# Moving work between the engines of a linear-attention kernel: LayerNorm in another form, double-buffered y, and a later silu split

## The edit

- Both layer norms on POOL go from (x - mean) * rstd to x * rstd + (-mean * rstd). The negated mean is a small DVE operation, and the product nmr is a small POOL operation, for each sequence and each norm.
- y and its statistics have two buffers.
- xhat of the first sequence and yhat of the last are computed by DVE alone (before, one tile each by DVE and POOL).
- PE's transposes of yhat stand behind those of xhat.
- The rows of bias of the first weight fold are taken from behind the wait for coef and put before it.
- silu: half_h moves behind copy_ek on ACT, the product and the splits move to later places on DVE and ACT (the splits into the next step).
- After the loop the order changes on every engine; the output projection of L - 4 is issued in two halves around attend(L).
- POOL adds the residual one step earlier, behind the norm of y.

```diff
-        ve2 = sb("ve2", [P, T])
-        rstd2 = sb("rstd2", [P, T])
+        y = sb("y", [P, 2, T, D])
+        st2 = sb("st2", [P, 2, T, 6])
+        mv2 = sb("mv2", [P, 2, T, 2])
+        ve2 = sb("ve2", [P, 2, T])
+        nm2 = sb("nm2", [P, 2, T])
+        rstd2 = sb("rstd2", [P, 2, T])
+        nmr2 = sb("nmr2", [P, 2, T])
         yhat = sb("yhat", [P, T, D])
         yhat_l = sb("yhat_l", [P, T, D])
...
-            def row(n, dst, first):
-
-                pe.wait_ge(w_in[n], 16)
-                for c in range(C):
-                    ins = mm(dst, coef[:, c:c + 1].to_broadcast([P, P]), w_raw[n][:, c, :],
-                             start=(first and c == 0), stop=(c == C - 1))
-                return ins
-
-            def row_k():
-                pe.wait_ge(coef_done, 2)
-                pe.wait_ge(bk_done, 1)
-                pe.wait_ge(ident_done, 2)
+            def row_bias(k, dst):
+
+                mm(dst, inv_row[:, :], bqv_row[:, k, :], start=True, stop=False)
+
+            def row_bias_k():
                 for c in range(C):
                     mm(ps_t[:, 0, c * P:(c + 1) * P], bk_part[:, c:c + 1].to_broadcast([P, P]),
                        ident[:, :], start=(c == 0), stop=False)
-                row("k", ps_t[:, 0, :], False).then_inc(u_mm["k"], 1)
-
-            def row_qv(n, k, dst):
-                pe.wait_ge(row_in, 16)
-                pe.wait_ge(inv_done, 1)
-                mm(dst, inv_row[:, :], bqv_row[:, k, :], start=True, stop=False)
-                row(n, dst, False).then_inc(u_mm[n], 1)
+
+            def row_weight(n, dst):
+
+                pe.wait_ge(w_in[n], 16)
+                for c in range(C):
+                    ins = mm(dst, coef[:, c:c + 1].to_broadcast([P, P]), w_raw[n][:, c, :],
+                             start=False, stop=(c == C - 1))
+                ins.then_inc(u_mm[n], 1)
...
             def transpose_y(b):
-                pe.wait_ge(yhat_done, b + 1)
+                pe.wait_ge(yhat_done, 2 * (b + 1))
...
@@ -406,13 +404,21 @@
                             lambda c: s_lo[:, L, c, toks], "o").then_inc(o_mm, 1)
 
             pe.wait_ge(ones_done, 1)
-            keep_busy(9)
-            row_k()
+            keep_busy(7)
+            pe.wait_ge(row_in, 16)
+            pe.wait_ge(inv_done, 1)
+            row_bias(1, ps_y[:, 0, 0:D])
+            row_bias(0, ps_y[:, 1, 0:D])
+            pe.wait_ge(bk_done, 1)
+            pe.wait_ge(ident_done, 2)
+            row_bias_k()
+            pe.wait_ge(coef_done, 2)
+            row_weight("k", ps_t[:, 0, :])
             keep_busy(1)
             transpose_x(0)
-            row_qv("v", 1, ps_y[:, 0, 0:D])
+            row_weight("v", ps_y[:, 0, 0:D])
             project_k0_hi()
-            row_qv("q", 0, ps_y[:, 1, 0:D])
+            row_weight("q", ps_y[:, 1, 0:D])
             project_k0_lo()
             pe.wait_ge(silu_c_done, 1)
             pe.wait_ge(emb_in, 16)
...
@@ -435,9 +441,9 @@
                 else:
                     pe.wait_ge(v_done, b)
                     project_out(b - LAG)
+                transpose_x(b + 1)
                 if b >= 2:
                     transpose_y(b - 2)
-                transpose_x(b + 1)
                 attend(b - 1)
                 if b >= LAG:
...
@@ -447,18 +453,19 @@
 
             project_k(L)
             transpose_q(L - 1)
+            project_q(L)
             transpose_y(L - 2)
-            project_q(L)
             project_v(L)
             transpose_ek(L)
             attend(L - 1)
             transpose_q(L)
-            context(L)
             pe.wait_ge(v_done, B)
             project_out(L - 5)
+            context(L)
+            pe.wait_ge(ek_done, 2 * B)
+            project_out(L - 4, (0,))
             attend(L)
-            pe.wait_ge(ek_done, 2 * B)
-            project_out(L - 4)
+            project_out(L - 4, (1,))
             transpose_y(L - 1)
             pe.wait_ge(ek_tok_done, B)
             project_out(L - 3)
...
+                    dve.tensor_scalar(nm1[:, b, :], mv1[:, b, :, 0], -1.0, None, ALU.mult).then_inc(ve1_done, 1)
 
             def split_x(b):
                 dve.wait_ge(xt_hi_done, b + 1)
...
-                if b >= 1:
-                    dve.wait_ge(yhat_done, b)
-                dve.tensor_tensor(y[:, :, :].rearrange("p t (h d) -> p t h d", d=DH), both[:, :, :, 0:DH],
+                if b >= 2:
+                    dve.wait_ge(yhat_done, 2 * (b - 1))
+                dve.tensor_tensor(y[:, b % 2, :, :].rearrange("p t (h d) -> p t h d", d=DH), both[:, :, :, 0:DH],
                                   qrec[:, :, :].unsqueeze(3).to_broadcast([P, T, HEADS, DH]),
                                   ALU.mult).then_inc(y_done, 1)
 
             def stats_y(b):
                 dve.wait_ge(y_done, b + 1)
                 for t in range(T):
-                    dve.bn_stats(st2[:, t, :], y[:, t, :]).then_inc(st2_done, 1)
+                    dve.bn_stats(st2[:, b % 2, t, :], y[:, b % 2, t, :]).then_inc(st2_done, 1)
 
             def variance_y(b):
                 dve.wait_ge(st2_done, 2 * (b + 1))
                 for t in range(T):
-                    dve.bn_aggr(mv2[:, t, :], st2[:, t, :]).then_inc(mv2_done, 1)
+                    dve.bn_aggr(mv2[:, b % 2, t, :], st2[:, b % 2, t, :]).then_inc(mv2_done, 1)
                 dve.wait_ge(mv2_done, 2 * (b + 1))
-                dve.tensor_scalar(ve2[:, :], mv2[:, :, 1], EPS, None, ALU.add).then_inc(ve2_done, 1)
+                if b >= 2:
+                    dve.wait_ge(nmr2_done, b - 1)
+                dve.tensor_scalar(ve2[:, b % 2, :], mv2[:, b % 2, :, 1], EPS, None, ALU.add).then_inc(ve2_done, 1)
+                dve.tensor_scalar(nm2[:, b % 2, :], mv2[:, b % 2, :, 0], -1.0, None, ALU.mult).then_inc(ve2_done, 1)
 
             def silu(b):
                 dve.wait_ge(u_done, 2 * (b + 1))
...
@@ -612,8 +624,9 @@
             stats_x(0)
             dve.wait_ge(vec_in, 16)
             dve.wait_ge(rstd1_done, 1)
-            dve.tensor_scalar(xhat[:, 1, :], x_all[:, 0, 1, :], mv1[:, 0, 1, 0:1], rstd1[:, 0, 1:2], ALU.subtract,
-                              ALU.mult).then_inc(xhat0_done, 1)
+            for t in range(T):
+                dve.tensor_scalar(xhat[:, t, :], x_all[:, 0, t, :], mv1[:, 0, t, 0:1], rstd1[:, 0, t:t + 1],
+                                  ALU.subtract, ALU.mult).then_inc(xhat0_done, 1)
             weight_full("k", ps_t[:, 0, :])
             split_x(0)
...
+                if b >= 3:
+                    split_s(b - 3)
                 if b + 3 < B:
                     stats_x(b + 3)
...
@@ -669,30 +684,29 @@
                 stats_y(b - 1)
                 k_reciprocal(b)
                 variance_y(b - 1)
-                if b >= 2:
-                    silu(b - 2)
                 q_max(b)
                 q_shift(b)
                 mask_context(b)
                 if b >= 2:
-                    split_s(b - 2)
+                    silu(b - 2)
 
             q_max(L)
             q_shift(L)
             k_reciprocal(L)
+            silu(L - 2)
             scale_y(L - 1)
-            mask_context(L)
             stats_y(L - 1)
             variance_y(L - 1)
-            silu(L - 2)
+            split_s(L - 2)
             gate_o(L - 5)
+            mask_context(L)
             scale_y_last(0)
             scale_y_last(1)
             variance_y(L)
-            split_s(L - 2)
             dve.wait_ge(rstd2_done, B)
-            dve.tensor_scalar(yhat_l[:, 1, :], y[:, 1, :], mv2[:, 1, 0:1], rstd2[:, 1:2], ALU.subtract,
-                              ALU.mult).then_inc(yhat1_done, 1)
+            for t in range(T):
+                dve.tensor_scalar(yhat_l[:, t, :], y[:, L % 2, t, :], mv2[:, L % 2, t, 0:1], rstd2[:, L % 2, t:t + 1],
+                                  ALU.subtract, ALU.mult).then_inc(yhat_l_done, 1)
             gate_o(L - 4)
             dve.wait_ge(s_f_done, 2)
             dve.wait_ge(s_hi_done, L)
...
@@ -789,16 +803,17 @@
             copy_ek(0)
 
             for b in range(1, L):
+                if b >= 3:
+                    hi_s(b - 3)
                 exp_q(b - 1)
                 exp_k(b)
                 hi_x(b + 1)
                 if b >= 2:
                     tanh_h(b - 2)
-                    half_h(b - 2)
                 copy_v(b)
                 copy_ek(b)
                 if b >= 2:
-                    hi_s(b - 2)
+                    half_h(b - 2)
                 else:
                     act.wait_ge(w_in["o"], 16)
                     nc.scalar.activation(w_hi["o"][:, :, :], w_raw["o"][:, :, :],
...
+            hi_s(L - 3)
             exp_q(L - 1)
             exp_k(L)
+            tanh_h(L - 2)
+            half_h(L - 2)
             copy_v(L)
             copy_ek(L)
             exp_q(L)
-            tanh_h(L - 2)
-            half_h(L - 2)
             hi_s(L - 2)
             nc.scalar.preload_act_table(ACT.Silu)
             act.wait_ge(yt_mm, L)
...
@@ -835,29 +851,39 @@
```

(98 more changed lines are left out.)

## The program it belongs to

```python
xn = layer_norm(x, norm_g, norm_b)
q = (xn @ Wq + bq).reshape(B, T, H, dh)
k = (xn @ Wk + bk).reshape(B, T, H, dh)
v = (xn @ Wv + bv).reshape(B, T, H, dh)
q = softmax(q, axis=-1)                     # over a head's 16 features
k = softmax(k, axis=1)                      # over the 256 tokens
ctx = einsum('bnhd,bnhl->bhdl', k, v)
y = einsum('bnhd,bhdl->bnhl', q, ctx).reshape(B, T, D)
scale, shift = split(silu(emb) @ emb_W + emb_b, 2, axis=-1)
h = layer_norm(y, sn_g, sn_b) * (1.0 + scale) + shift
h = silu(h) @ out_W + out_b
out = x + gate_msa * h                      # emb = gate_msa = cond_1024
```

## The kernel as it stood

| what | value |
|---|---|
| device time, median of 3 (range) | 114.91 us (114.9 to 114.98) |
| device time of the profiled execution | 115.01 us |
| span of the profiled execution | 113.2 us |
| PE busy | 91.0 us (80%) |
| POOL busy | 78.0 us (69%) |
| DVE busy | 76.9 us (68%) |
| ACT busy | 49.6 us (44%) |
| the chain that ended last, share of the span | POOL 52%, issue 20%, PE 11%, DVE 9%, DMA 2% |
| mean granted clock of PE | 0.956 of full speed |

### Profiler output for the unedited kernel

How to read it: one execution, slowest core, us unless ns; L and a number is a source line. 1 busy time by engine, 2 the same in 40 slices (tenths; PEclk the granted TensorE clock), 3 DMA queues, 4 the chain that set the end, 5 groups by cost and what they waited for, 6 DMA issues and landing times.

```text
span 113.2 us, 2021 instructions
## 1 busy us (share of the span) xinstructions
PE 91.0 (80%) x696; PEld 85.9 (76%) x696; DVE 76.9 (68%) x199; ACT 49.6 (44%) x112; POOL 78.0 (69%) x88
## 2 busy tenths in 40 slices
PE   6979995778969697978969899999997960499630
PEld 6958993778969697977969799899896950599420
DVE  0447652996994996799499399879853638840952
ACT  3141233255226835945664593487327460052200
POOL 6560095099995995999599598984996099944440
PEclk9999999999999999999999999999999999557995
DMA  3999960000000000000000000002000200221025
GB/s 78 308 338 343 419 240 0 0 0 3 0 0 6 0 0 0 3 3 0 6 0 0 0 0 6 0 0 93 0 9 15 77 0 0 93 81 74 30 93 185
DMA packets 4187, 7.08 MB, mean 63 GB/s; under 512 B 465, under 2 KB 1873, under 8 KB 4050
## 3 DMA queue, kind: packets, MB, share of 16 engines
q1 hardware_dynamic: 4032, 6.95, 17.6%
q10 hardware_dynamic: 146, 0.02, 0.1%
HBM read 4.87 MB, written 2.10 MB: 62 GB/s over the span
## 4 chain that ended last, share of the span: by engine, by line
POOL 52%; issue 20%; PE 11%; DVE 9%; DMA 2%; POOLq 1%; ACT 1%; DVEq 0%
POOL yhat L858 13%; POOL xhat L845 10%; POOL x_all L870 8%; POOL x_all L877 6%; POOL gob L868 4%; POOL rstd L851 4%; POOL rstd L839 4%; PE ps_x L220 3%; DMA x_all<-in_x 2%; PE ps_s L378 2%; PE ps_y L228 2%; POOL xhat L902 1%; POOLq L37 1%; POOL wq_lo L907 1%; PE ps_y L244 1%
## 5 line engine op out<-in xcount | busy, mean ns | idle before, releaser
L845 POOL TENSOR_SCALAR xhat<-x_all,mv,rstd 128x256 f32<-128x256 f32 x14 | 17.0, 1226 | 5.7 <-PE ps_x L220 5.5
L858 POOL TENSOR_SCALAR yhat<-y,mv,rstd 128x256 f32<-128x256 f32 x14 | 17.0, 1227 | 0.7
L492 DVE SCALAR_TENSOR_TENSOR xt_lo<-ps_x,xt_hi 128x512 fp32r<-128x512 f32 x8 | 5.5, 692 | 11.1 <-ACT xt_hi L715 11.1
L877 POOL TENSOR_TENSOR x_all<-o_g,x_all 128x512 f32<-128x512 f32 x7 | 8.9, 1274 | 5.5 <-DVE o_g L573 5.5
L354 PE MATMUL ps_y<-v_tok,ek_tok 128*128 128x128 f32 x64 | 8.8, 280 | 4.3 <-ACT v_tok L735 2.7
L354 PEld LDWEIGHTS ps_y<-v_tok,ek_tok 128*128 128x128 f32 x64 | 7.8, 191 | 5.2 <-ACT v_tok L735 3.2
L747 ACT ACTIVATE eq<-ps_x 128x512 f32<-128x512 f32 x8 | 4.8, 598 | 15.6 <-PE ps_x L339 15.6
L870 POOL TENSOR_TENSOR x_all<-x_all,gob 128x512 f32<-128x512 f32 x8 | 10.2, 1278 | 0.6
L378 PE MATMUL ps_s<-ident,yhat 128*128 128x128 f32 x28 | 5.0, 304 | 7.1 <-DVE s_lo L566 5.3
L851 POOL TENSOR_TENSOR rstd<-ve,minus_half 128x2 f32<-128x2 f32 x8 | 5.7, 708 | 6.0 <-DVE ve L557 5.8
L378 PEld LDWEIGHTS ps_s<-ident,yhat 128*128 128x128 f32 x28 | 3.3, 151 | 8.3 <-issue 5.5
(11 more groups left out here) (156 smaller groups left out, 287.2 us busy)
## 6 DMA issues: line engine op xcount, KB each, us to landing
out<-x_all SPq DMA_DIRECT2D x7, 256.0 KB, 2.0
x_all<-in_x SPq DMA_DIRECT2D x1, 1024.0 KB, 8.8
gate_bc<-in_cond SPq DMA_DIRECT2D x1, 1024.0 KB, 10.1
x_all<-in_x SPq DMA_DIRECT2D x2, 256.0 KB, 3.9
emb_sb<-in_emb_W SPq DMA_DIRECT2D x1, 512.0 KB, 5.7
x_all<-in_x SPq DMA_DIRECT2D x1, 512.0 KB, 6.5
wk_raw<-in_Wk SPq DMA_DIRECT2D x1, 256.0 KB, 3.1
wv_raw<-in_Wv SPq DMA_DIRECT2D x1, 256.0 KB, 4.6
```

What stands on the lines that cost most here:

```text
L845: ins = nc.gpsimd.tensor_scalar(xhat[:, t, :], x_all[:, b, t, :], mv1[:, b, t, 0:1], rstd1[:, b, t:t + 1], ALU.subtract, ALU.mult)
L858: ins = nc.gpsimd.tensor_scalar(yhat[:, t, :], y[:, t, :], mv2[:, t, 0:1], rstd2[:, t:t + 1], ALU.subtract, ALU.mult)
L877: nc.gpsimd.tensor_tensor(x_all[:, b, :, :], o_g[:, b % 4, :, :], x_all[:, b, :, :], ALU.add).then_inc(res_done, 1)
```

## A guess before measuring

POOL was taken to set the steady steps, with most of its idle time spent waiting for PE's transposes of xhat. 114.9 - 4.5 - 1.3 - 2.5 = 106.6 us, plus 0.4 for collisions: 107.0 us, range 104.3 to 110.0.

## On the chip

New time over old: 0.886, so faster.

| what | before | after |
|---|---|---|
| device time, median of 4 (range) | 114.91 us (114.26 to 114.98) | 102.92 us (101.54 to 104.12) |
| device time of the profiled execution | 115.01 us | 101.76 us |
| span of the profiled execution | 113.2 us | 100.0 us |
| ratio to before | | 0.886, 95% interval 0.880 to 0.891 |

Two of the four executions after took 104.1 us, 2.4% more than the other two (101.54 and 101.76 us), and the ratio leaves such runs out: it stands for about 101.8 us, not for the median. By the ratio the change took 11.4% off the kernel's time; by the two medians it is 10.4%.

The account below looks back on a forecast made before the run.

Parts of the forecast that it names:

- the start: Kernel start: two bias rows leave the chain and the first xhat no longer waits for POOL's tile; about 1.3 us.
- the four steady steps: Steady loop: POOL's wait for xhat's transposes goes, a step falls from 9.70 to 8.5 us; 4.5 us over four.
- the steps that also project: Steps that also project outputs: little gain, PE being busy for 10.11 of 10.30 us.
- the tail's term: After the loop: second buffer ends last y's wait for yhat, statistics no longer stand behind masked context; 2.5 us.
- 0.4 us were given back: Whole kernel: 0.4 us added to the forecast time for collisions between the engines in their new order.
- the form would decide between 8.3 and 9.0 us a step: Steady steps: at two-tensor cost, POOL saves 2.0 us and PE limits at 8.3; at old cost, POOL at 9.0.
- The way to the other side: Steps and tail: form no faster, later silu split delays yhat's transposes, about 1 us each; 116.5 us; slower 0.05.

## Afterwards

### Why the prediction was right in direction and wrong in size

I forecast 107.0 us, in a range of 104.3 to 110.0, and the changed kernel takes about 101.7 us: faster as forecast, but by 13.2 us of span where I had forecast 7.9. The main cause is that GpSimd, which had 52% of the chain of waits, stopped being what the rest waits for and has 11% after. The new form of the norms does this: it cuts a tile from 1226 to 555 ns, and put alone into the kernel before it brought the share to 11% and gave 5.3 us. What it lays open is the next limit, a cycle of 9.25 us a step through VectorE and the transposes of yhat, and that is where the turned transposes come in. Alone in the kernel before they gave 3.6 us, with GpSimd still at 42% of the chain. A third cause stands apart from these: one misplaced split in the tail, worth 2.8 us when that line alone was moved (all three from the ratios, on 115). The three sum to 11.7 us. That is a comparison and no proof of additivity, since the form's worth depends on the rest: taken out of the changed kernel it costs 3.3 us.

Against my terms the time came so: 2.4 us in the start where I had 1.3, 4.7 in the four steady steps where I had 4.5, 1.6 in the steps that also project where I had nothing, 4.4 behind yhat of sequence 6 where I had 2.5. The step of the prediction that failed is the tail's term, with its cause wrong; the start was priced without the form, and 0.4 us were given back for nothing.

**The steady steps: right in sum, wrong on the form.** I expected 9.70 us a step to fall to 8.5, which is 4.8 us over four steps and not the 4.5 that I wrote; the step fell to 8.66, and the four gave 4.7. GpSimd's wait for xhat's transposes, 1.32 us in each of these steps, was read rightly as a limit: the swap alone brought the step to 8.56 us and the waits from 5.5 us in all to 1.1. In the changed kernel that wait is not gone but longer, 2.25 us a step; it costs nothing there, because GpSimd has only 5.89 us of work. I thought the form would decide between 8.3 and 9.0 us a step. It does not: with the order changed, the three steps behind xhat of sequence 4 take 8.43 us each on average with the old form and 8.66 with the new. With the old form GpSimd just fits, busy for 8.23 us of one; with the new one the chain runs through VectorE, busy for 8.38 us. Form and order each lift a limit of the same step, so their gains there do not add: 1.3 us over three steps for the form alone, 3.3 for the swap alone, 3.0 for everything.

**The start: a term left out.** I gave it 1.3 us, for the rows of bias and the first xhat, and up to xhat of sequence 3 it gave 2.4. The term itself was about right: in the changed kernel the product on GpSimd that follows the weights starts at 12.85 us instead of 13.90, 1.05 us earlier. What I left out is the form. The chain before had two norms of the start in it, at 2.44 us each; with the form alone, work on xhat of sequence 3 began 1.4 us earlier, and putting the old form back into the changed kernel, counted from that same product, took 1.4 us away again. The first steady step behind it gained too: 1.2 us with the form alone, 1.7 with everything.

**The steps that also project outputs: missed.** I wrote that they gain little, because TensorE was busy for 10.11 of 10.30 us. That was one window. The stretch from xhat of the last sequence to yhat of sequence 6 fell by 1.6 us, and kept this with the old form in the new order (24.85 us), while the form alone gave 0.1. At its end VectorE wrote y at 86.54 us before but began its statistics only at 89.07, since the masking of the context stood between them and had to wait for TensorE; after, y starts at 79.21 and the statistics at 79.94. From y to GpSimd's power is 3.84 us before and 2.12 after. This reordering I had named, inside the tail's 2.5 us; that it is what gave the 1.6 us is read from the timelines and was not tried alone.

**The tail: wrong mechanism, too small.** I put 2.5 us on the last y, which waited 2.08 us for yhat in a single buffer, and on the moved statistics. The second buffer does nothing in the changed kernel: made to wait as for one buffer, it took 102.19 us in the profiled execution against 101.76, inside the uncertainty. With yhat at 1.09 us, it has ended at 83.49 us, before TensorE has the last attention ready for the write at 84.13. (What a second buffer would do in the kernel before, where yhat takes 2.45 us, was not tried.) What mattered was on TensorE. It stood idle for 5.35 us ahead of the transposes of yhat of sequence 6. Yhat was ready after the first 1.3 us of that, at 93.64 us; the transposes also needed silu's split of the sequence before, which VectorE did at 96.83, after the whole last y with its statistics. After that idle time the granted clock was 0.56 for 6 us (full speed is 2.4 GHz, the lower level 1.2 GHz). Moving only that split ahead, in the kernel before, took the device time to 111.57 us and shortened the stretch from yhat of sequence 6 to the end from 22.0 to 18.8 us, with the clock at 1.00 through 104 us. The form gives about 1.2 us of this stretch, as the old form in the changed kernel shows (18.8 against 17.6).

The gain of the split has two parts, the wait and the clock after it. Fourteen executions of the kernel before have their mean granted clock on record: four with 0.979 or 0.980 took 113.5 to 113.7 us, the other ten, with 0.939 to 0.957, took 114.3 to 115.3. The profile before (0.956) is of the second kind. So against executions with a mean clock of 0.979, as in its own profile, the moved split gains about 2 us, and the rest of its 2.8 us goes with the clock. Where in the span the clock fell in the executions that were not profiled isn't known.

**The way to the other side did not come.** I feared that the silu split, half a step later, would hold up the transposes of yhat, and gave it 1 us a step. With yhat's transposes put back ahead of xhat's, it does: a step takes 9.35 us instead of 8.66, 2.2 us in all, and the split is a link of the chain. Behind xhat's transposes, as the change has them, the later split finds room. The 0.4 us that I gave back for collisions had no ground: with it left out, the sum was 106.6 us, still 4.9 too high.

What stays open: whether, with yhat's transposes first, the steps would be shorter if the split stood early (in the kernel before with the new form, where it does, they take 9.25 us); and what is worth how much among the edits that were not tried alone: the moves of half_h and of silu's product, the first xhat and the last yhat on VectorE alone, the residual one step earlier, and the output projection issued in two halves. In the kernel with the form alone silu's product stands for 0.60 us in the cycle of 9.25 us.

### What to carry to other kernels

Price a faster instruction in every stretch where it runs, fill and drain as well as steady state: here, taken out of the changed kernel, it cost 2.7 us up to xhat of sequence 4 and 1.2 us in the tail, and it had gained nothing in the three steps between. A wait that stays, or grows, is no limit where its engine has little to do (here 2.25 us a step on GpSimd). In the tail, look at TensorE's longest idle time and at every wait of the instruction behind it: the profile names the wait that ended last (here a split placed one block too late), and idle time costs twice when the granted clock falls after it, as it did here. Two edits that lift the same limit don't add; two that protect each other (a later split, and its reader moved later) must be judged together.

### What was not expected of the hardware

- A GpSimd operation on 128x256 fp32 elements with two per-partition scalars takes 1226 ns as (subtract, mult) and 555 ns as (mult, add), less than a two-tensor product of that size (736 ns). Which of the two operations, or their order, costs the time was not tried. A pow on 128x2 elements takes 0.70 us, a mult on as many 0.195 us.
- A VectorE operation of 0.17 us took four times as long beside one of GpSimd's. In a steady step after the change, VectorE's timeline has

```profile
43.72 0.67 DVE L568 TENSOR_SCALAR ve<-mv 128x2 f32<-128x2 f32 x1
44.31 0.16 DVE L569 TENSOR_SCALAR nm<-mv 128x2 f32<-128x2 f32 x1
```

and GpSimd's has

```profile
43.09 1.27 POOL L896 TENSOR_TENSOR x_all<-x_all,gob 128x512 f32<-128x512 f32 x1
```

The first ends at 44.39 us, GpSimd's at 44.36. In the first step that projects, where nothing of GpSimd's runs beside it, the same operation took 0.17 us. Not every operation is held so: the aggregates just before it (0.25 us for two) ran beside the same operation of GpSimd's at their usual length. With the chain of the step running through VectorE, these 0.5 us look like a part of the 8.66; with the old form, where the operation took 0.17 us in two of the three steps, a step is 0.23 us shorter on average. No run took them out alone. The Trainium skill, page "SBUF — State Buffer", section "SBUF: two separate sides", says that VectorE and GpSimd share a pair of ports that is locked for a whole instruction, the other engine being blocked meanwhile, and that of VectorE's operations those in a two-port mode or with two inputs in SBUF take this pair. The two ends 0.03 us apart agree with the lock; whether the held operation was in such a mode no run here shows.
- TensorE's granted clock read 0.56 for 98 to 104 us, after an idle time of 5.35 us, and 1.00 in the same stretch of the kernel where that idle time was gone.
